# First buffers of two phases placed where the phase in front is done, and v held once

### What does this kernel compute?

```
xn = layernorm(x)                               # 1250 x 1024
u  = xn @ root + bias + sum_r mean_r(xn) @ weight[r]
z  = concat([u, xn]) @ w_gate + b_gate
h  = tanh(u) * z + xn * (1 - z)
q, k, v = xn @ Wq + bq, xn @ Wk + bk, xn @ Wv + bv   # 16 heads of 64
qf, kf  = relu(q @ rf.T), relu(k @ rf.T)             # rf 256 x 64
attn = softmax(einsum('bsnm,bshm->bsnh', qf, kf) * 64 ** -0.5)  # heads x heads, per token
x  = x + h + einsum('bsnh,bshd->bsnd', attn, v).reshape(...) @ Wo + bo
x  = x + ffn(layernorm(x))        # gates i, c, o over 1024 features
```

### What was edited?

The first buffers of the attention (chunk 0 of q and k with its split, rf with its split) lie in the projection's weight slot 0, which is free once the last half but one is done, and are loaded and split within the projection. The gate weights and the first tile of u are split, and u is loaded and its first tile turned, within the attention; the attention's feature buffers and chunk 1 lie elsewhere for that. v, which was held twice beside itself so that its product filled 128 output partitions, is held once; the product fills 64, and both copies out of PSUM read those. The loads of chunks 1 and 2 stand ahead of those of v.

```diff
# projection
+            def load_first_chunk():
+                sp.wait_ge(gemm_done, plan.last[-2] + 1)
+                for j in range(2):
+                    sp.dma_start(k["rfT"][j * HD:(j + 1) * HD, :], io["rfT"]).then_inc(k["a_rf_landed"], 16)
+                for s in range(4):
+                    sp.wait_ge(stored[s], 32 * len(range(s, plan.last[21] + 1, 4)))
+                for j in range(2):
+                    sp.dma_start(k["qk"][0][j][:, :, :], ...).then_inc(k["qk_landed"][0][j], 16)
...
+                if g == plan.last[-2] + 1:
+                    load_first_chunk()
...
+                if g == plan.last[-1] - 2:                       # ScalarE
+                    act.wait_ge(k["a_rf_landed"], 32)
+                    act.activation(k["rf_hi"][:, :], k["rfT"][:, :], ACT.Copy).then_inc(k["a_rf_hi_ready"], 1)
+                    for j in range(2):
+                        act.wait_ge(k["qk_landed"][0][j], 16)
+                        act.activation(k["qk_hi"][0][j][:, :, :], k["qk"][0][j][:, :, :], ACT.Copy
+                                       ).then_inc(k["a_qk_hi_ready"], 1)
...
+                if g == plan.last[-1] - 1:                       # VectorE: rf_lo, qk_lo[0][0], qk_lo[0][1]
# attention, SP
             def load_v(c):
-                for r in range(2):
-                    for q in range(4):
-                        for u in range(2):
-                            sp.dma_start(v[c % 2][32 * q + u:32 * (q + 1):2, :, r, :], v_rows[c, q, u]
-                                         ).then_inc(v_landed[c % 2], 16)
-            for j in range(2):
-                sp.dma_start(rfT[j * HD:(j + 1) * HD, :], io["rfT"]).then_inc(rf_landed, 16)
-            for c in range(2):
-                load_qk(c)
+                for q in range(4):
+                    for e in range(2):
+                        sp.dma_start(v[c % 2][32 * q + e:32 * (q + 1):2, :, :], v_rows[c, q, e]).then_inc(v_landed[c % 2], 16)
+
+            load_qk(1)
+            sp.wait_ge(qk_lo_ready, 2)
+            load_qk(2)
             for c in range(2):
                 load_v(c)
-            sp.wait_ge(qk_lo_ready, 2)
-            load_qk(2)
...
                     if d + 2 < NCK:
                         load_v(d + 2)
+                if c == NCK - 1:
+                    sp.wait_ge(s_done, NCK)
+                    sp.wait_ge(qk_lo_ready, 2 * NCK)
+                    u_rows = io["u"].rearrange("(t p) d -> p t d", p=TT)
+                    for i, (a, b) in enumerate(U_PARTS):
+                        copy_rows(sp, u[:, a:b, :], u_rows[:, a:b, :], k["u_landed"][i])
# attention, ScalarE
+            def split_w_high(h):
+                act.wait_ge(k["gate_landed"][h], 16)
+                act.wait_ge(s_done, NCK - 1)
+                for c in range(4):
+                    act.activation(whi[h][:, 2 * c:2 * c + 2, :], k["raw"][h][:, 2 * c:2 * c + 2, :], ACT.Copy
+                                   ).then_inc(k["g_w_hi"], 1)
-            split_high(0)
-            split_high(1)
             for f in range(NU):
                 features(0, f)
+                if f == 3:
+                    split_high(1)
...
+                if c == NCK - 1:
+                    split_w_high(0)
+                    split_w_high(1)
             for n in range(4 * TAIL, 4 * NCK):
+                if n == 4 * NCK - 1:
+                    act.wait_ge(k["g_turned"], 1)
+                    act.activation(aT_hi ..., ps_f[:, 2:4, 0:4 * TT], ACT.Copy).then_inc(k["g_hi_ready"], 1)
                 spread(act, n)
# attention, VectorE
+                    if NCK - 1 <= c:
+                        i = 3 * (c - NCK + 1) + b - 1
+                        if i < 8:
+                            split_w_low(i)
...
+                if c == NCK + 1:
+                    dve.wait_ge(k["g_hi_ready"], 1)
+                    dve.tensor_tensor(aT_lo ..., ps_f[:, 2:4, 0:4 * TT], aT_hi ..., ALU.subtract).then_inc(k["g_lo_ready"], 1)
# attention, TensorE
-                    o = nc.tensor.matmul(out_bank(n)[:, i * P:(i + 1) * P],
-                                         v[c % 2][:, 4 * b + i, :, :].rearrange("p r d -> p (r d)"),
+                    o = nc.tensor.matmul(out_bank(n)[0:HD, i * P:(i + 1) * P], v[c % 2][:, 4 * b + i, :],
                                          probT[n % 2][:, i * P:(i + 1) * P], start=True, stop=True)
...
+                if n == 4 * NCK - 1:
+                    pe.wait_ge(k["u_landed"][0], 32)
+                    for kb in range(KB):
+                        o = nc.tensor.transpose(ps_f[:, 2 + kb // 4, (kb % 4) * TT:(kb % 4 + 1) * TT],
+                                                u[:, 0, kb * P:(kb + 1) * P], k["ident"][0:TT, 0:TT])
+                    o.then_inc(k["g_turned"], 1)
# update: no load of u, no turn(0), high(0), low(0), and no split of the gate weights
```

More of the change, by code:

```diff
@@ L37 @@
 STEP_QK, STEP_TM, STEP_REL, STEP_GATE, STEP_WO, STEP_LSTM = 0, 4, 10, 26, 28, 30
+U_PARTS = ((0, 1), (1, 4), (4, NT))
 def mm3(nc, out, a, b, first, last):
@@ L323, in store @@
                 copy_rows(sp, dst, src, stored[g % 4])
+            def load_first_chunk():
[5 more added lines that the diff above has]
+                for j in range(2):
+                    sp.dma_start(k["qk"][0][j][:, :, :], io["qkT"][j * D:(j + 1) * D, 0:P].rearrange("(b p) t -> p b t", p=P)
+                                 ).then_inc(k["qk_landed"][0][j], 16)
             def load_root(w):
@@ L693, in _ @@
                     split_lo(dve, i + 1, x - 4)
+                if g == plan.last[-1] - 1:
+                    dve.wait_ge(k["a_rf_hi_ready"], 1)
+                    dve.tensor_tensor(k["rf_lo"][:, :], k["rfT"][:, :], k["rf_hi"][:, :].bitcast(F32), ALU.subtract
+                                      ).then_inc(k["a_rf_lo_ready"], 1)
+                    for j in range(2):
+                        dve.wait_ge(k["a_qk_hi_ready"], j + 1)
+                        dve.tensor_tensor(k["qk_lo"][0][j][:, :, :], k["qk"][0][j][:, :, :],
+                                          k["qk_hi"][0][j][:, :, :].bitcast(F32), ALU.subtract).then_inc(k["a_qk_lo_ready"], 1)
             for w in plan.ends_before(n_units):
@@ L850, in phase_attend @@
     half = KB * HC * 4
[L851 to L858, removed]
+    feat = [[mem.at(f"a_feat{s}{j}", [P, 2, NQ, NH, TQ], F32, (4 + 2 * s + j) * half) for j in range(2)] for s in range(2)]
+    mem.cursor = 8 * half
+    qk, qk_hi, qk_lo = (k[n] + [[mem.next(f"a_{n}1{j}", [P, KB, CH], dt) for j in range(2)]]
+                        for n, dt in (("qk", F32), ("qk_hi", F32R), ("qk_lo", F32R)))
+    rf_hi, rf_lo = k["rf_hi"], k["rf_lo"]
+    v = [mem.next(f"a_v{s}", [P, NQ, HD], F32) for s in range(2)]
     diag = [mem.next("a_diag0", [P, NQ, 4, 32], F32)]
@@ L863, in phase_attend @@
     prob = [mem.next(f"a_prob{s}", [P, NQ, 32], F32) for s in range(2)]
+    u, whi, wlo, aT_hi, aT_lo = k["u"], k["whi"], k["wlo"], k["aT_hi"][0], k["aT_lo"][0]
     diag.append(mem.next("a_diag1", [P, NQ, 4, 32], F32))
@@ L880, in phase_attend @@
         ps_o = ctx.enter_context(nc.psum_tensor("a_ps_o", [P, HC], F32))
-        qk_landed = [[sem(f"qk_landed{s}{j}") for j in range(2)] for s in range(2)]
+        qk_landed, qk_hi_ready, qk_lo_ready = k["qk_landed"], k["a_qk_hi_ready"], k["a_qk_lo_ready"]
         v_landed = [sem(f"v_landed{s}") for s in range(2)]
-        rf_landed, rf_hi_ready, rf_lo_ready = sem("rf_landed"), sem("rf_hi_ready"), sem("rf_lo_ready")
-        qk_hi_ready, qk_lo_ready = sem("qk_hi_ready"), sem("qk_lo_ready")
         feat_done, feat_evac = sem("feat_done"), sem("feat_evac")
@@ L972, in _ @@
         def _(act):
-            act.wait_ge(rf_landed, 32)
-            act.activation(rf_hi[:, :], rfT[:, :], ACT.Copy).then_inc(rf_hi_ready, 1)
             def split_high(c):
@@ L1007, in _ @@
                         split_high(c + 2)
+                if c == NCK - 1:
+                    split_w_high(0)
+                    split_w_high(1)
             for n in range(4 * TAIL, 4 * NCK):
+                if n == 4 * NCK - 1:
+                    act.wait_ge(k["g_turned"], 1)
+                    act.activation(aT_hi[:, :].rearrange("p (b x) -> p b x", b=2), ps_f[:, 2:4, 0:4 * TT], ACT.Copy
+                                   ).then_inc(k["g_hi_ready"], 1)
                 spread(act, n)
@@ L1018, in _, with split_w_low @@
             ch.link(dve.reduce_sum(quarter[:, :], k["ident"][:, :].rearrange("p (q x) -> p q x", q=4), AX.X))
[L1020 to L1025, removed]
+            def split_w_low(i):
+                h, c = i // 4, i % 4
+                dve.wait_ge(k["g_w_hi"], i + 1)
+                dve.tensor_tensor(wlo[h][:, 2 * c:2 * c + 2, :], k["raw"][h][:, 2 * c:2 * c + 2, :],
+                                  whi[h][:, 2 * c:2 * c + 2, :].bitcast(F32), ALU.subtract).then_inc(k["g_w_lo"], 1)
             def shift(c):
@@ L1055, in weighed @@
```

(51 more changed lines are left out.)

### Where does the old version spend its time?

The page is one execution under the profiler, slowest core; times in us unless marked ns, Lnnn a source line. Parts: engine busy times, 40 slices in busy tenths (PEclk is TensorE's granted clock), DMA queues, the critical chain, the costliest instruction groups (busy, mean ns, idle before and its releaser), DMA issues. The chain is left out here.

```text
span 2565.2 us, 33125 instructions
## 1 busy us (share of the span) xinstructions
PE 2442.1 (95%) x13860; PEld 1955.0 (76%) x13860; DVE 1036.9 (40%) x2063; ACT 675.4 (26%) x873; POOL 577.2 (22%) x488
## 2 busy tenths in 40 slices
PE   7999999999999999999999999969966899899998
PEld 5877777777777777888888777747755777687776
DVE  6364433433301102344445556524442763443223
ACT  2211111111112111244434334346522121222111
POOL 0000000000077740222223433314411621000001
PEclk9999999999999999999999999989997999899999
DMA  8322222222222224476677877654639433422202
GB/s 236 101 77 74 77 75 94 92 74 78 77 79 81 78 85 135 146 221 205 210 220 237 259 245 222 205 153 128 163 92 236 126 113 96 113 86 77 77 5 72
DMA packets 172491, 334.90 MB, mean 131 GB/s; under 512 B 62048, under 2 KB 99057, under 8 KB 167858
## 3 DMA queue, kind: packets, MB, share of 16 engines
q1 hardware_dynamic: 134096, 216.58, 28.8%
q0 software_dynamic: 38112, 115.90, 14.8%
q10 hardware_dynamic: 130, 0.27, 0.0%
HBM read 239.98 MB, written 92.69 MB: 130 GB/s over the span
## 5 line engine op out<-in xcount | busy, mean ns | idle before, releaser
L42 PE MATMUL p_ring<-p_whi,p_xT_hi 128*125 128x512 f32 x1760 | 703.6, 400 | 6.2 <-DVE p_wlo L400 5.2
L43 PE MATMUL p_ring<-p_wlo,p_xT_hi 128*125 128x512 f32 x1760 | 694.0, 394 | 0.0
L44 PE MATMUL p_ring<-p_whi,p_xT_lo 128*125 128x512 f32 x1760 | 693.5, 394 | 0.0
L42 PEld LDWEIGHTS p_ring<-p_whi,p_xT_hi 128*125 128x125 f32 x1760 | 326.5, 186 | 84.8 <-issue 3.9
L44 PEld LDWEIGHTS p_ring<-p_whi,p_xT_lo 128*125 128x125 f32 x1760 | 326.9, 186 | 83.2
L43 PEld LDWEIGHTS p_ring<-p_wlo,p_xT_hi 128*125 128x125 f32 x1760 | 326.7, 186 | 77.3
L444 POOL DMA_INDIRECT p_grow<-mid_y,slot_row x180 | 218.2, 1212 | 516.9 <-PE p_ps_t L775 463.2
L400 DVE TENSOR_TENSOR p_wlo<-p_raw,p_whi 128x1024 fp32r<-128x1024 f32 x104 | 127.0, 1223 | 498.5 <-ACT p_whi L396 498.5
L481 ACT ACTIVATE p_stage<-p_ring 125x512 f32<-125x512 f32 x160 | 95.6, 597 | 762.6 <-PE p_ring L44 762.6
L652 DVE SCALAR_TENSOR_TENSOR p_glo<-p_grow,slot_rc,p_ghi 128x1024 fp32r<-128x1024 f32 x180 | 230.3, 1280 | 127.3 <-ACT p_ghi L491 126.7
L491 ACT ACTIVATE p_ghi<-p_grow,slot_rc 128x1024 fp32r<-128x1024 f32 x180 | 200.9, 1145 | 267.8 <-PE p_ps_t L775 171.9
(11 more groups left out here) (196 smaller groups left out, 3023.6 us busy)
## 6 DMA issues: line engine op xcount, KB each, us to landing
p_raw<-in_w SPq DMA_DIRECT2D x25, 2048.0 KB, 9.7
mid_y<-p_stage SPq DMA_DIRECT2D x160, 240.0 KB
raw<-in_w SPq DMA_DIRECT2D x10, 2048.0 KB, 9.5
mid_tm<-p_stage SPq DMA_DIRECT2D x60, 240.0 KB
a_qk<-mid_qkT SPq DMA_DIRECT2D x20, 512.0 KB, 5.5
a_v<-mid_tm SPq DMA_DIRECT2D x160, 64.0 KB
mid_qkT<-p_stage SPq DMA_DIRECT2D x64, 125.0 KB
mid_attnT<-a_att SPq DMA_DIRECT2D x10, 512.0 KB, 3.5
```

The source lines that it names most:

```text
L42: nc.tensor.matmul(out, a[0], b[0], start=first, stop=False)
L43: nc.tensor.matmul(out, a[0], b[1], start=False, stop=False)
L44: return nc.tensor.matmul(out, a[1], b[0], start=False, stop=last)
```

### How long did it take before?

| | |
|---|---|
| median of 3 runs | 2571.47 us (2563.96 to 2572.7) |
| the profiled execution | 2566.95 us, span 2565.2 us |
| PE busy | 2442.1 us, 95% |
| DVE, ACT, POOL busy | 40%, 26%, 22% |
| granted TensorE clock, mean | 0.981 |
| HBM | 240.0 MB read, 92.7 MB written |

### What happened to the run time?

Faster: a run takes 1.4% less time than it did.

The changed kernel takes 2534.93 us (median of 4 runs, 2532.49 to 2535.47) against 2570.86 us for the kernel before beside it. The ratio is 0.9864, 95% interval 0.9851 to 0.9878: faster by 36 us. The profiled spans are 2530.8 and 2565.2 us, 34.4 us apart.

The account below looks back on a forecast made before the run. TensorE, busy 95% of the span, was taken to bound the kernel, so its idle time at two seams counts. From 2571.5 us, 18 at the first and 14 at the second were subtracted: 2539 us, between 2525 and 2556.

Parts of the forecast that it names:

- v read once: Second seam, attention to update: reading v once takes about 4 us from the 6.10 us wait for v.
- an earlier first product: Projection to attention: with chunk 0 and rf split beforehand, TensorE starts about 8 us earlier than 1702.41.
- the 5.71 us wait for a feature eviction: Start of attention: wait goes with chunk 2 loaded ahead of v; products behind it give back some 3 us.
- First seam in all: Projection to attention: 18 us gained, with the split of chunk 1 moved behind the first evictions.
- The gate splits' cost in the tail: Attention's tail: the gate splits, 8 on VectorE, cost about 4 us.
- the gate products 8 us earlier: Attention to update: update starts near 1935 us, not 1924, and the first gate product gains about 8 us.
- the 24 us: Attention to update: time for u's 5 MB at 2 MB in 9.5 us, with the last attention store queued behind.
- later waits 6 us shorter: Update, behind the first gate product: waits, also for loads, shrink by about 6 us, by estimate.

### Why was the prediction right, and where its steps were not?

The kernel was forecast at 2539 us, with 2525 to 2556 as the range, and took 2534.93 us. The sum of 32 us is close to the 36 measured. It adds 18 us at the first seam (projection to attention) and 14 at the second (attention to update): 4 for v read once, 8 for an earlier first gate product, 6 for shorter waits behind it, less 4 for the splits of the gate weights in the attention's tail. The first seam held, though one of its waits had two causes. At the second, the total held because its terms missed in opposite directions.

**The main cause.** TensorE waited less where it had waited for transfers, or for the split of what they brought: 9.3 us less up to the first score, 9.5 over the scores, 2.3 from there to the last product with v and 11.1 from there to the end of the update, 32.2 of the 34.4 us between the profiled spans. Three parts of the change are each shown to matter: undone alone, each gives a ratio to the kernel before whose interval is clear of the changed kernel's 0.9864 (0.9851 to 0.9878). A difference of ratios times 2570.86 us is the loss, known to some 6 us either way by the two intervals (an estimate). With u loaded in the update again the ratio was 0.9916, 13.4 us more. With v held twice again it was 0.991, 11.8 us more. With chunk 0 of q, k and rf loaded in the attention again it was 0.9898, 8.7 us more. These losses are not shares of the gain, though their sum of 34 us looks like it: the wait of 5.71 us, which either of two parts removes, is in none of them, and v held twice costs 5.3 us in the attention's tail, where the whole change gained 2.3. The other two parts show no loss alone: 0.9875 (0.9856 to 0.9894) with v loaded ahead of chunk 2, 0.9866 (0.9847 to 0.9885) with the gate weights split in the update. A few us could hide in these intervals.

**First seam, an earlier first product: right.** The forecast was 8 us, from the start of the block (1693.94 us) and the first product (1702.41). TensorE's idle time fell from 15.28 to 6.97 us. With the load and split back in the attention the first product came 8.1 us later. The whole kernel's 8.7 us agrees, within its noise.

**First seam, the 5.71 us wait for a feature eviction: right in size, with one cause of two.** The forecast laid its end to chunk 2 of q and k being loaded ahead of v, and added some 3 us for the clock behind it. It went (0.39 us), and the stretch from first to last score fell by 9.5 us, for the products behind the wait also ran at the full clock: the granted clock was 0.82 from 1716.3 to 1745 us before, and 1.00 in the same 28.7 us after the first score now. But the old order brought no wait back while v was held once (169.1 against 168.8 us from first to last score). Nor did v held twice while chunk 2 went first (0.38 us at that place). Either part suffices. What had held chunk 2 was the issuing by SP: 32 v transfers took 22.49 us to issue, at a DMA share of 0.58 from 1703 to 1720 us. The Trainium skill, "Perfetto Trace Analysis", section "What "DMA-bound" means", lists this as a bound of its own: the issuing sequencer's track is solid with slices, which are descriptor generation and not data movement. The trace agrees, 0.7 us for each transfer of 64 KB.

**First seam in all: right, with about 2 us that belong elsewhere.** 18 us were forecast, 18.8 us measured (9.3 up to the first score, 9.5 over the scores). Of the latter some 2 us (an estimate: eight chunks at 18.4 us before and 18.2 after) are v held once along the whole attention, which was no term of the forecast.

**v read once: 4 us forecast, 5.3 found, and the pace left out.** The forecast took 4 us from the 6.10 us wait for v at the attention's end. With v held twice again that wait was back at 5.04 us, and the tail from the last score to the last product with v took 27.4 us instead of 22.1. The term left out is the pace of the attention, about 2 us: the product itself hardly changed (275 to 273 ns each), but its weight load went from 192 to 137 ns, and eight products in a row from 1.13 to 1.06 us.

**The gate splits' cost in the tail: 4 us forecast, 2.2 found.** With the gate weights split in the update again, the tail took 19.9 us; in the four profiles that have both the splits and the turning of u's first tile there it took 21.8 to 22.1. The update then took 3.2 us more, so moving them gained nothing and lost nothing (2534.63 against 2534.93 us). The whole change shortened the tail from 24.4 to 22.1 us, where these two terms had forecast no difference.

**Second seam, the gate products 8 us earlier: wrong.** From the last product with v to the first gate product it was 26.6 us before and 27.1 us after. The forecast had u issued 9 us ahead of the last product with v, 24 us for its 5 MB at the rate of 2 MB in 9.5 us, and the update beginning when the last attention store, queued behind u, had landed: 16 us after that product. The queueing was right, and so was the time of issue (1887.0 us, the last product with v at 1895.7). The step that failed is the 24 us. SP issued the last store at 1897.78 us, it landed 22.9 us later, and the update began at 1921.2 us: 34 us after u's issue, and 25.5 us after the last product with v. Behind u stood two stores of 512 KB, which the 24 us leave out, and the DMA engines moved 185 GB/s, where 2 MB in 9.5 us is 221 (the changed kernel from u's issue on: start and end, length, busy time of PE, PEld, DVE, ACT and POOL with counts, granted clock, DMA share, GB/s):

```profile
1887.00:1921.20 34.20, 7.95 (x60) 6.31 (x61) 10.51 (x17) 3.20 (x5) 0.00 (x0) 0.67 0.85 185
```

Why the rate was lower stays open. With u left in the update the first gate product came at the same time (1922.5 against 1922.8 us). The Trainium skill, "DMA: Bandwidth & Descriptors", section "Queues, rings and completion order", says that each DMA engine consumes a ring's descriptors in ring order; with nine tenths of u issued behind the store the store landed in 3.6 us, which agrees.

**Second seam, later waits 6 us shorter: half of what it was.** Between the first and the last product of the update 251.3 us became 239.7, 11.6 us less. The two waits of 5.33 and 6.87 us for a split tile became one of 2.76. Those waits came from tile inputs queued with u and the output weights: the first tile's z, issued at 1939.2 us before the change, was waited for until 1968.8; issued at 1922.6 in the changed kernel, until 1935.5. The stretch is bound by transfers, so what counts is how early u's 5 MB begin to move, not how early the update's block begins. The run with nine tenths of u behind the last store shows it: its update began 18 us earlier, its first gate product 8.4 us earlier, and it was 9 us slower in all. Its DMA engines had moved 114 GB/s during the attention's tail instead of 201, and behind that they were busy throughout (a share of 1.00 for 46.5 us) while TensorE was busy 27.0 us.

So the tail gave 2.3 us where none was forecast, the first gate product nothing (0.5 us lost) instead of 8, and the waits behind it 11.6 us instead of 6: 13.4 us in all against 14. That this sum came out is luck.

### What carries over to other kernels?

At a seam between phases, look first at whether the stretch behind it is bound by transfers. Where it is, as here, the gain lies in starting its bytes while the phase in front leaves the DMA engines half idle (a share of 0.35 before the change), even if a store that the seam waits for is held up and the engine stands still longer. Count the issues of many small transfers as well as their bytes: a queue that spends 0.7 us on each, as here on 64 KB, holds up whatever is issued behind them, and fewer transfers or another order cure it alike. And undo each part of a bundle by itself, but do not take the losses for shares of the gain, since two parts may cure the same wait.

### What did the runs show that I had not expected?

A kernel with 18 us less wait for its block was slower: u behind the last store (2542.09 us) against u ahead of it (2534.93 us).

The shorter idle time at the first seam did not save the clock. After 15.28 us of idle time before the change, and after 6.97 us in the changed kernel, the first products ran at the lower level (0.80 us a pair, the granted clock 0.50 from 1693 to 1697 us in the changed kernel, that is 1.2 GHz of 2.4). Single waits in the update went either way: over all runs, products with the gate weights behind waits of 2.76, 3.88 and 4.61 us started at the full level (0.50 us a row), those behind 3.58, 4.10, 4.54 and all from 5.33 to 10.27 us at the lower one (0.79 us a row). What decides between 3.58 and 4.61 us was not tried.

Kernels whose attention starts alike did not get the same clock there. In the first 28.7 us of the scores it was 1.00 in the changed kernel and 0.91 in the one that differs only by the gate weights' splits, much later. That alone made 1.3 us between two profiles, so a difference of that size is not read as the work of an edit.
